# Two decoder layers on eight cores: inputs in one piece, folded value weights, reordered work

**Trace summary.** One profiled execution on the slowest core, in us unless ns is written; L12 is line 12 of the kernel. 1 busy time (PEld: TensorE's weight loads), 2 busy tenths in 40 slices (PEclk: granted clock), 3 DMA queues, 4 the chain that ended last, 5 costly groups with the idle time before them and its releaser, 6 DMA issues.

```text
span 285.2 us, 4453 instructions; the slowest of 8 cores (277.1 to 285.2 us)
## 1 busy us (share of the span) xinstructions
PE 235.9 (83%) x1805; PEld 170.7 (60%) x1805; DVE 151.9 (53%) x309; ACT 112.6 (39%) x210; POOL 71.4 (25%) x51
## 2 busy tenths in 40 slices
PE   2269999995999689898999592969998899974991
PEld 1243555664767356785665341757887688743990
DVE  0044577736556933555399958396241315644244
ACT  1002444345223513555466247152433424563241
POOL 1056602573000000000034430882333000187000
PEclk9999999999999979999999866595999999998697
DMA  5799266008994791000000008000000000000001
GB/s 137 99 313 313 50 258 198 2 0 248 268 298 148 231 308 51 2 0 3 0 3 1 2 1 294 9 3 0 0 2 0 0 2 0 3 0 2 0 0 37
DMA packets 18740, 23.46 MB, mean 82 GB/s; under 512 B 4608, under 2 KB 16096, under 8 KB 17888
## 3 DMA queue, kind: packets, MB, share of 16 engines
q1 hardware_dynamic: 18176, 23.04, 27.5%
q10 hardware_dynamic: 544, 0.15, 0.2%
HBM read 22.91 MB, written 0.26 MB: 81 GB/s over the span
## 4 chain that ended last, share of the span: by engine, by line
PE 61%; DVE 19%; ACT 5%; issue 4%; POOL 4%; DMA 4%; POOLq 1%; SPq 0%; DVEq 0%; ACTq 0%
PE ps L465 7%; PE ps L694 6%; PE ps L508 5%; PE ps L542 5%; DMA S<-in_c_sin 4%; PE ps L834 4%; PE ps L797 4%; PE ps L868 3%; PE ps L563 3%; PE ps L808 3%; PE ps L439 3%; PE ps L706 3%; PE ps L454 2%; POOL S L392 2%; POOL S_r L405 2%
## 5 line engine op out<-in xcount | busy, mean ns | idle before, releaser
L900 ACT ACTIVATE S<-ps 128x512 f32<-128x512 f32 x43 | 25.5, 596 | 46.0 <-PE ps L465 13.6
L392 POOL TENSOR_TENSOR S<-S 64x512 f32<-64x512 f32 x8 | 11.1, 1388 | 91.0 <-DVE S L1405 91.0
L465 PE MATMUL ps<-S,VT 128*64 128x256 f32 x256 | 32.7, 394 | 1.3 <-ACT S L900 0.9
L465 PEld LDWEIGHTS ps<-S,VT 128*64 128x64 f32 x256 | 17.1, 139 | 12.7 <-issue 4.6
L542 PEld LDWEIGHTS ps<-S 128*64 128x64 f32 x384 | 14.8, 160 | 8.2 <-issue 8.2
L542 PE MATMUL ps<-S 128*64 128x64 f32 (+1 forms) x384 | 16.6, 250 | 3.3 <-issue 3.3
L405 POOL TENSOR_TENSOR S_r<-S,S_r 128x1408 fp32r<-128x1408 f32 (+2 forms) x4 | 10.7, 2698 | 30.5 <-ACT S_r L1139 30.5
L563 PE MATMUL ps<-S,PT 128*64 128x256 f32 x128 | 16.8, 414 | 0.0
L1185 DVE COPY S<-ps 128x512 f32<-128x512 f32 x13 | 8.9, 688 | 14.5 <-PE ps L465 14.5
L987 ACT ACTIVATE OT<-S 128x512 f32<-128x512 f32 x16 | 10.0, 628 | 15.3 <-DVE S L1336 15.2
L508 PE MATMUL ps<-XT,S 128*128 128x256 f32 x64 | 15.0, 386 | 0.7 <-ACT XT L904 0.7
(11 more groups left out here) (191 smaller groups left out, 480.1 us busy)
## 6 DMA issues: line engine op xcount, KB each, us to landing
S<-in_x_o SPq DMA_DIRECT2D x2, 2048.0 KB, 16.0
S<-in_x_q SPq DMA_DIRECT2D x2, 2048.0 KB, 11.2
S<-in_l_g SPq DMA_DIRECT2D x1, 2048.0 KB, 17.8
S<-in_x_k SPq DMA_DIRECT2D x1, 1024.0 KB, 14.2
S<-in_x_v SPq DMA_DIRECT2D x1, 1024.0 KB, 12.8
S<-in_l_o SPq DMA_DIRECT2D x1, 1024.0 KB, 19.8
S<-in_f_g SPq DMA_DIRECT2D x1, 704.0 KB, 4.5
S<-in_f_u SPq DMA_DIRECT2D x1, 704.0 KB, 5.8
```

The lines of the kernel that those rows point to most:

```text
L392: g.tensor_tensor(qT[0:64, 2 * i:2 * i + 2, :].rearrange("p h n -> p (h n)"), rotA[0:64, i % 2, :], rotB[0:64, i % 2, :], ALU.add).then_in ...
L465: last = mm(ps[64 * l:64 * l + 64, b, j * D:(j + 1) * D], x, o_w[:, 2 * p + l, :], start=True, stop=True, skip_group_check=True)
L900: act_(dst, bank(b), ACT.Copy).then_inc(step_free[b], 1)
```

**Starting point.**

| | before |
|---|---|
| time, median of 2 runs | 286.49 us (286.2 to 286.79) |
| profiled execution, its own time | 286.96 us |
| its span on the slowest core | 285.2 us (cores 277.1 to 285.2) |
| TensorE busy | 235.9 us (83%) |
| VectorE busy | 151.9 us (53%) |
| ScalarE busy | 112.6 us (39%) |
| GpSimd busy | 71.4 us (25%) |
| DMA packets, moved | 18740, 23.46 MB |

**Reference program.**

```python
# x (32,64,256), ctx (32,64,128); ln(y) = (y - mean) / sqrt(var + 1e-5)
x = ln(x + A0(x))       # 16 query heads of 16, one key and value head, rotary, causal
x = ln(x + X0(x, ctx))  # 16 heads of 128; q, k rms-normed with gains; softmax; out @ Wo
x = ln(x + F0(x))       # int8 weights, 256 -> 1024 -> 256, silu(gate) * up, scale per column
x = ln(x + A1(x))       # see below
x = ln(x + X1(x, ctx))  # 16 query heads, 8 key heads of 128, mask, softmax
x = ln(x + F1(x))       # (wq - 128) * scale, 256 -> 704 -> 256

def A1(h):
    q = rmsnorm(rope(h @ Wq_c @ Wq_up)) * qw          # 16 heads of 128; rope on the first 64
    k, v = rmsnorm(rope(h @ Wk)) * kw, h @ Wv         # one head
    ck = rmsnorm(h.reshape(b, 4, 16 * 256) @ W_comp) * kw   # four compressed keys
    c_out = softmax([masked q @ ck.T * s, sink]) [:-1] @ ck
    sw_out = softmax([masked 50 * tanh(q @ k.T * s / 50), sink]) [:-1] @ v
    return grouped(c_out + sw_out, Wg) @ Wo
```

**Patch.** Every input lies in memory as it lies on chip, 128 rows, and many are joined (`first`, `early`, `late`, `x1`, `f1`), so a load is one piece. In the first cross attention the value and output weights are multiplied with each other once per head (`va0`, independent of the sequence) instead of `vt0` and `v0`; the softmax then weighs the context rows themselves (`weigh0`), and a projection with the product follows (`project0`). The queries of the second self attention come from up weights whose rows are also stored turned by half a head, so the rotary embedding is two products with cosine and sine and an addition on VectorE; the halves without rotation are computed apart. Value steps, transposed keys and key products move between other work, into each norm. Norms 0, 3, 4 and 5 work by row tile; norms 4 and 5 have the residual added in PSUM by a product with the identity, and the last scale is multiplied into the weights. Offsets of the last weights move from GpSimd to ScalarE.

```diff
-            load(XT[:], a["xT"].rearrange("(f p) n -> p f n", p=P), d_xT)
-            load(a0q_w, rows("a0_q"), d_a0)
-            load(rot0[:, 0, :], a["c_cos0"].partition_broadcast(P), d_a0)
-            load(rot0[:, 1, :], a["c_sin0"].partition_broadcast(P), d_a0)
...
+            load(first[:], a["first"], d_first)
+            load(early[:], a["early"], d_early)
+            load(xk_w[:, 0:1024], a["x0_k"][:, 0:1024], d_xk[0])
+            load(view(S6, 0, 1536), a["a0_qrot"], d_a0)
...
-            def values0(p):
-                for half in range(2):
-                    values_out("v0", p, half, xo_w, p, False)
-                turned0(p + 2)
+            def values0(i):
+                at = step("va0", i)
...
+                for l in range(2):
+                    last = mm(ps[:, at, l * D:(l + 1) * D], xv_w[:, 2 * i + l, :], xo_w[:, 2 * i + l, :], start=True, stop=True,
+                              skip_group_check=True)
...
+            def weigh0(u):
+                pe.wait_ge(U1.pt_ready, u + 1)
...
+                            last = mm(o, ctxk[rows, 2 * t + j, :], PTx[rows, u % 2, :, t, j * T:(j + 1) * T], start=True, stop=True,
+                                      skip_group_check=True)
+            def project0(u):
...
+                for l in range(2):
+                    for q in range(2):
+                        for t in range(NT):
+                            last = mm(Yp[:, t, :], OTx[:, u % 2, l, q, t * P:(t + 1) * P], vo_w[:, 4 * u + 2 * q + l, :],
...
-            for u in range(1, NU):
-                turn_pairs(U1, u)
-                weigh_pairs(U1, 1, u - 1)
-            weigh_pairs(U1, 1, NU - 1)
+            turn_pairs(U1, 1)
+            weigh0(0)
+            pe.wait_ge(r_rq, 2)
             turned1(0)
+            weigh0(1)
             turned1(1)
+            turn_pairs(U1, 2)
+            project0(0)
+            weigh0(2)
+            turn_pairs(U1, 3)
+            project0(1)
+            weigh0(3)
+            project0(2)
+            project0(3)
...
+            def rope_pair(u):
+                qr, qp = step("qr", u), step("qp", u)
...
+                    first = mm(ps[:, qr, a * CN:(a + 1) * CN], up_w[0:64, u, a, :], qcT[0:64, :], start=True, stop=True, skip_group_check=True)
+                    second = mm(ps[:, qp, a * CN:(a + 1) * CN], up_w[64:P, u, a, :], qcT[64:P, :], start=True, stop=True, skip_group_check=True)
...
-                tt(r3(rotA[0:64, i % 2, :]), r3(q[0:64]), cosq, ALU.mult)
-                tt(r3(rotB[0:32, i % 2, :]), r3(q[32:64]), sinq[32:64], ALU.mult)
-                tt(r3(rotB[32:64, i % 2, :]), r3(q[0:32]), sinq[0:32], ALU.mult).then_inc(rot_half, 1)
+                straight = tt(r3(rotA[:, u % 2, :]), r3(bank(b)), cosq, ALU.mult)
+                crossed = tt(r3(rotB[:, u % 2, :]), r3(bank(b)), turnq, ALU.mult)
+                for q, rows in ((0, slice(0, 64)), (1, slice(64, P))):
+                    tt(qT[rows, h:h + 2, :].rearrange("p h n -> p (h n)"), rotA[rows, u % 2, :], rotB[rows, u % 2, :],
+                       ALU.add).then_inc(rope_done, 1)
...
+            def summed_norm(L, done, sums):
+                for t in range(NT):
+                    v.wait_ge(*done[t])
+                    order.then(v.bn_stats(bst[:, t, :], sums[t]))
+                    v.bn_aggr(mv[:, t, :], bst[:, t, :]).then_inc(ln_var, 1)
...
```

More of the change, by code:

```diff
@@ L70 @@
 STEPS, STEP_AT = step_order()
+BY_TILE = (0, 3, 4, 5)
+NORMS = [sum(NT if n in BY_TILE else 1 for n in range(L)) for L in range(6)]
+LAST_Q1 = max((n for n in STEPS if STEP_AT[n][1] == 0), key=STEPS.index)
+LAST_V1 = {b: max((n for n in STEPS if n[0] == "v1" and STEP_AT[n][1] == b), key=STEPS.index) for b in (0, 1, 7)}
 class Order:
@@ L298, in _ @@
[L298 to L317, removed]
@@ new lines, in _ @@
+            load(early[:], a["early"], d_early)
+            load(xk_w[:, 0:1024], a["x0_k"][:, 0:1024], d_xk[0])
+            load(view(S6, 0, 1536), a["a0_qrot"], d_a0)
+            load(xk_w[:, 1024:2048], a["x0_k"][:, 1024:2048], d_xk[1])
+            load(view(S1, 2048, 2048), a["x0_v"], d_xv)
+            load(view(S6, 1536, 512), a["a0_o"], d_a0o)
+            for half in range(2):
+                load(view(S1, 4096 + 2048 * half, 2048), a["x0_o"][:, 2048 * half:2048 * half + 2048], d_xo[half])
@@ new lines, in _ @@
+            load(X[:].rearrange("p t d -> p (t d)"), a["x"], d_x)
+            load(late[:], a["late"], d_const)
+            load(vmask8[:].rearrange("p t k -> p (t k)"), a["mask"], d_const)
+            load(raw0, a["f0"], d_f0)
+            load(S2[:], a["x0_q"], d_xq)
+            load(small[:], a["l1"], d_l1)
+            load(view(S3, 4096, 512), a["ctxk"], d_ctxk)
+            sp.wait_ge(step_mm, step_no["va0", 7] + 1)
+            load(view(S1, 0, 6144), a["x1"], d_x1)
+            load(view(S1, 6144, 2048), a["l1_up"], d_up)
@@ L365, in _ @@
             g.memset(pick[:, 32:33], 1.0).then_inc(const_g, 1)
-            g.wait_ge(d_early, 32)
+            order.then(g.memset(picks[:], 0.0))
+            for i, rows in ((0, slice(0, 64)), (1, slice(64, P))):
+                g.memset(picks[rows, i, 3:4], 1.0).then_inc(const_g, 1)
+                g.memset(picks[rows, 1 - i, 19:20], 1.0).then_inc(const_g, 1)
+            g.wait_ge(const_g, 7)
+            g.wait_ge(d_early, 16)
             g.wait_ge(a0_k, 1)
@@ L378, in _, with first_weights @@
                 g.tensor_tensor(ksq[:, i, :], raw, raw, ALU.mult).then_inc(k_sq, 1)
-            g.wait_ge(d_f0, 48)
-            g.tensor_copy(W0[:], raw0.bitcast(I8)).then_inc(f0_cvt, 1)
+            g.wait_ge(d_f0, 16)
+            def first_weights(cuts):
+                for c in cuts:
+                    cut = slice(768 * c, 768 * c + 768)
+                    g.tensor_copy(W0[:, cut], raw0.bitcast(I8)[:, cut]).then_inc(f0_cvt, 1)
+            first_weights(range(3))
             g.wait_ge(k_rs, 1)
@@ L519, in square_sums, with turned_sums @@
                 last.then_inc(q_sum, 1)
+            def turned_sums(u):
+                wait_copied(pe, "qr", u)
+                wait_copied(pe, "qn", u)
+                if u == 0:
+                    pe.wait_ge(const_g, 7)
+                    pe.wait_ge(y_read, 4)
+                for i in range(2):
+                    for a in range(2):
+                        g = 2 * i + a
+                        last = mm(ps[32 * g:32 * g + 32, scale_bank(2), 0:CN], picks[:, i, 3 - u:35 - u], SQ1[:, u % 2, i, a, :],
+                                  start=u == 0, stop=u == NU - 1, skip_group_check=True)
+                last.then_inc(q_sum, 1)
             def query_scales(n):
@@ L580, in _ @@
             last.then_inc(a0_vmm, 1)
-            pe.wait_ge(a0_w, 1)
-            for i in range(2):
-                for k in range(KD):
-                    last = mm(ps[:, 5, i * CN:(i + 1) * CN], a0q_w[:, k, i * P:(i + 1) * P], XT[:, k, :], start=k == 0, stop=k == 1,
-                              skip_group_check=True)
-            last.then_inc(a0_qmm, 1)
             def score0(u):
@@ L630, in _ @@
                     pe.wait_ge(d_a0o, 16)
+                if u == 2:
+                    pe.wait_ge(y0_read, 1)
                 last = mm(Yp[:, t, :], OT0[:, u % 2, :], a0o_w[:, hf, :], start=u == 0, stop=hf == 1, skip_group_check=True)
                 last.then_inc(y_done if u == 3 else U0.o_done, 1)
-            for i in range(8):
+            pe.wait_ge(a0_vbd, 1)
+            turn0(0)
+            values0(2)
+            weigh0_self(0)
+            score0(2)
+            turn0(1)
+            project0_self(0)
+            values0(3)
+            weigh0_self(1)
+            score0(3)
+            values0(4)
+            turn0(2)
+            project0_self(1)
+            values0(5)
+            weigh0_self(2)
+            values0(6)
+            values0(7)
+            turn0(3)
+            project0_self(2)
+            weigh0_self(3)
+            cross_keysT0(0)
+            cross_keysT0(1)
+            project0_self(3)
+            for i in range(2, 4):
                 cross_keysT0(i)
-            wait_copied(pe, *max((n for n in STEPS if step_bank(*n) == 7), key=STEPS.index))
-            transposes(1)
+            wait_copied(pe, *max((n for n in STEPS[:STEPS.index(("q0", 0))] if step_bank(*n) == 7), key=STEPS.index))
+            transposes(1, lambda: cross_keysT0(4))
+            cross_keysT0(5)
             pe.wait_ge(xt_ready, 1)
@@ L699, in ffn @@
                         pe.wait_ge(f_hhi[i], q + 1)
-                        if q == 0:
+                        if q == 0 and i == 0:
                             pe.wait_ge(y_read, L + 1)
-                        for n, (h, w) in enumerate(downs):
+                        by_tile = [(t, n) for t in range(NT) for n in range(len(downs))]
+                        by_part = [(t, n) for n in range(len(downs)) for t in range(NT)]
+                        for t, n in by_tile if i == 1 and q == nj - 1 else by_part:
```

(134 more changed lines are left out.)

875 lines of the change are left out of this document (521 added, 354 removed).

**Predicted.** The prediction took the order around TensorE, busy in 235.9 of 285.2 us, as what counts. Its terms -5 -24 +6 -11 -4 -6 sum to -44, or 242.5 us; with 4 us for new waits 246.5 us, range 236 to 261.

**Effect.** New time over old: 0.827, so faster.

The change took 17% off the time: 238.01 us (median of 11 runs, 236.43 to 243.58) against 287.03 us (10 runs, 286.2 to 289.0), a ratio of 0.827 with a 95% interval of 0.824 to 0.830. The run of 243.58 us, in which the four cores of one die had a granted clock of 0.95 where the others have about 0.99, is left out of the ratio. The profiled execution took 237.13 us, its slowest core spanned 235.3 us (cores 232.4 to 235.3 us), and TensorE was busy in 216.5 us of that, 92%.

What follows compares the result with a forecast made beforehand.

Steps and rivals of the forecast that it cites:

- The order of the work around TensorE: Whole kernel: TensorE is busy in 235.9 of 285.2 us, so the order around it counts, stage by stage.
- the loads: At the start, which waits 12.09 us for one broadcast load: whole-row inputs and smaller first loads take 5 us off.
- the fold: First cross attention values: 16 us of records and eight turned products leave, eight folded products of about 0.9 us come instead.
- the time given back: End of the first cross attention: 14 us of added projection, weighing down from 7 to 4 us; 6 us more.
- the first stage: From 20 to 71 us: first value path leaves, VectorE softmax and GpSimd key work bound it at about 27 us; 24 us off.
- The rotation: From 139 to 170 us: turned query weights give fewer, fuller VectorE steps and no handover to GpSimd; 11 us off.
- The clock: Compressed attention, where the clock is 0.81: value steps fill its waits; 4 us off.
- Norms and end: Norms by tile, earlier GpSimd conversions and the end, where two steps of 0.70 us go: 6 us off.
- The way to be slower: Clock of 0.81 spreads over the denser program: work alone about 264 us, end near 292 us; chance of slower 0.03.
- The 4 us kept for new waits: Whole kernel: 4 us left for new waits on top of the summed 242.5 us, giving 246.5 us.

**Why the prediction was right, and where it was not.**

**The outcome.** Forecast were 246.5 us in a range of 236 to 261, faster; measured were 238.0. The order of the work around TensorE was rightly taken as what counts, but the total owes something to luck: in the new kernel the loads are worth three times what was forecast for them, the fold is worth much less, and the time given back matched only because other parts of the change shortened the same stage.

**The main cause** of the 49 us is the stage ahead of the first query product of the first cross attention, which begins at 44.9 instead of 71.5 us, 26.6 us earlier. Two things do this, each shown by undoing it alone. With the old pieces and order of the loads the new kernel took 252.9 us, about 15 us more. With per-sequence value products instead of folded weights it took 243.5 us, 5.5 more: the first stage grew by 15.6 us and the next one, freed of the projection, gave 9.9 us back. In the first stage the two (15.6 us, and 16.2 for the loads) add up to more than the 26.6 us that it lost: a part of the loads is worth its time only since TensorE has less to do there, as told next. Some 20 of the 49 us are shown in this way; the rest is read from the traces stage by stage, and where a run bears on it, it is said below.

**The loads** were put at 5 us, from the 12.09 us for which the start waited for one broadcast load. That was too small. With only the first loads in the old pieces the kernel took 245.1 us, 7 us more. As much again came from later loads: the first network's weights were issued only at 36.5 us, behind a 32 KB load whose issue held the queue for 10 us after a 2 MB load of 1 KB rows, and behind some 20 small loads. In the new kernel with the old loads, GpSimd, which converts some of these weights ahead of the key scaling, held the keys until then. In the old kernel GpSimd waited for them as well, but its key scaling then waited 5.4 us more for ScalarE. So this half counts only since the work around it got shorter. The Trainium skill, page "DMA: Bandwidth & Descriptors", section "Bandwidth", asks for loads of 1 MiB or more and calls those under 64 KB dominated by descriptors. The trace agrees in direction: 18740 packets became 3620, and the rate in the first two fortieths of the span rose from 137 and 99 to 174 and 290 GB/s.

**The first stage** was put at 24 us less beside the start, bound afterwards by VectorE and GpSimd at about 27 us; it got 19.1 us less. What failed is the bound: TensorE is busy 34.4 of its 35.9 us, and with the value products back the stage grew by 15.6 us for 14.6 us of TensorE work. The forecast's own numbers say so: of the 47.5 us for which TensorE was busy there, 16 were to go, which leaves 31.5, more than 27.

**The time given back** was forecast as 6 us, for the projection at the end of the first cross attention, and the stage did grow from 45.1 to 51.5 us with TensorE busy in 50.3 of them. That match is luck: with the fold alone undone the stage is 41.6 us long, so the projection costs 9.9 us, and other parts of the change took 3.5 us off the same stage. Fold and projection together were put at 18 us off and are worth 5.5.

**The rotation** was right in size, 11 us forecast and 10.7 measured. Two reasons were named, fewer and fuller VectorE products and no more handover to GpSimd. The second is not what keeps the new stage short: with the eight additions put back on GpSimd the kernel took 236.8 us, no more than without. In the trace 24 VectorE products on 32 or 64 rows (19.5 us) became eight of 0.69 us on 128 rows. Three of the 24 took 1.65 to 1.70 us, each beside a GpSimd addition, where most took 0.68. How much of the 10.7 us is the smaller number of products, and how much this standing beside each other or the old handover, was not tried and stays open.

**The clock.** Forecast were 4 us for value steps that fill the waits of the compressed attention, whose clock of 0.81 is a mean of stretches at 1.00 and 0.50. The two levels are 1.2 and 2.4 GHz. The last network's clock was not in the sum. The compressed attention lost 8.1 us and the last network 3.0, both now at 1.00.

In the kernel before, TensorE stood nearly still just ahead of each fall to 0.50 from 139 us to the last network: 0.49 us of work in the 3 us from 159 us, none from 171, 0.94 from 189, 0.19 from 258. The Trainium skill, page "TensorE: Matmul & The Clock Gate", Part 1, says that the clock is gated by how busy the array has been; these falls agree. The 0.81 that the cores of one die were granted from 19 to 25 us of the kernel after, at a busy TensorE, does not come with such a gap; its cause stays open.

For the last network the clock is shown as the cause: with 20 idle products added in its waits the old kernel took 282.7 instead of 287.5 us, and this network 13.8 us at 1.00 instead of 16.4 at 0.82.

In the compressed attention the step named, filling the wait, brought little of the 8.1 us. With these value steps left out the new kernel took 237.2 us, no less and no more, and the stage was 1.1 us longer: behind the empty wait the same work ran at 0.50 and lost as much as the steps take. Nearly all of the other 7 us came at the second wait of the stage, which no value step fills. In the kernel before it holds these two short VectorE steps (start us, us, what; then the GpSimd group beside them, with count, busy us and mean ns):

```profile
185.37 3.05 DVE cb L1454
...
188.44 1.69 DVE cb L1455
```

```profile
L396 POOL TENSOR_SCALAR S<-S 128x4096 f32<-128x4096 int32 x1 | 10.6, 10562 | 10.5 <-DMA S<-in_f_d 10.5
```

The GpSimd instruction, the offset of the last weights, ran from 179.53 to 190.09 us. At other times, and in the kernel after, where ScalarE does it, the two steps take 0.19 and 0.17 us. From the key products ahead of this wait to the weighing behind it the old kernel needed 8.2 us and the new one 4.8, which is 3.4 us, and the products that follow ran at about half clock in the old one and took 3.2 us longer. Over the eight cores the old stage lasted 51.6 us where the first of the two steps took 2.9 us, and 54.9 us where it took 5.6. So by the traces most of the gain comes from moving the offsets to ScalarE, which the forecast did not price; this was not tried by itself.

**Norms and end** were put at 6 us, together with the earlier conversions on GpSimd. The stretches that hold them lost 7.8 us without the last network (3.0, 0.8, 2.1, 1.9). None of these was tried alone.

**The way to be slower**, the clock of 0.81 spread over a denser program, is refuted: at 92% TensorE the mean clock is 0.99 to 1.00 on all cores. The 4 us kept for new waits were not needed.

**What to carry to other kernels.**

Read the load queue's own timeline, not only the chain: here one load in many short rows delayed the issue of everything behind it, and GpSimd, which took its work in order, carried that delay into work that needs none of the data. When work is moved off TensorE, compare stage by stage what leaves and what comes back; here 15.6 us out and 9.9 us in. Where TensorE stands still ahead of a dense stage, useful work moved into the gap can be free, since the stage behind it keeps the full clock; here 7.5 us of it made the stage 1.1 us shorter. And look for short VectorE steps that take many times their usual length: a long GpSimd instruction may stand beside them.

**What the runs showed of the hardware.**

Twenty TensorE products that nobody reads made a kernel 4.8 us faster. Leaving out about 7.5 us of TensorE work made one no faster: behind the gap, at a clock of 0.50, eight records of the weighing took 3.78 us instead of 1.93. The issue of a 32 KB load took 9.79 us behind a 2 MB load of 1 KB rows, where most others took 0.43 to 0.6. Beside a GpSimd instruction of 10.56 us a VectorE step of 128x32 took 3.04 us instead of 0.18.
